# A chain of four transformer blocks on one Trainium2 core: the key projection and its split made one iteration earlier, the key transfers divided between two queues, the sums normalised in five pieces

## The chip, the cores and the metric

The kernel runs on one core of one Trainium2 chip. The time is the device time of the whole program in microseconds; smaller is better. The median of three runs of the kernel before is 7940.8 us (7931.66 to 7952.67). The execution that the profiler recorded took 7947.68 us, of which its span, from the first to the last instruction, is 7946.0 us.

## The reference

The input is a batch of 32 sequences of 100 tokens with 128 channels, a condition vector for each, and a context of 1444 tokens with 128 channels for each. Four blocks follow each other. Blocks 0 and 1 are transformer blocks: self attention, cross attention on the context and an MLP, with scales, shifts and gates from the condition. Block 2 is an attention with one head and a mixture of three experts. Block 3 is a cross attention once more. Three of the four blocks so have the part that the change touches, the cross attention with 16 heads of 8 channels over 1444 keys:

```python
kv_c = _ln(context) @ W_kvc + b_kvc            # block 0: without _ln; block 3: _ln with scale and bias
k_c, v_c = jnp.split(kv_c, 2, axis=-1)         # 16 heads of 8 channels each
c_attn_w = jax.nn.softmax(jnp.einsum('bhqd,bhsd->bhqs', q_c, k_c) * scale, axis=-1)
c_attn_out = jnp.einsum('bhqs,bhsd->bhqd', c_attn_w, v_c)
```

## The kernel before

The program is a row of stages with barriers between them; X (the tokens) and QT (the queries) stay in SBUF. The three stages named cross0, cross1 and cross3 are built by `cross_attend` (L733). cross0 reads the context already turned (channels by tokens, `ctx_t`). cross1 and cross3 read it as tokens, normalise it (`normed=True`) and turn it on TensorE.

Each cross stage is a software pipeline over the 32 batches. Every engine runs the same list of periods, b = -3 to 32 (`run`, L833): four written out, 27 in a hardware loop whose body holds three periods, and the rest written out. A period has 24 units u = 0 to 23, two for each of 12 chunks of 128 keys. In period b

- the maxima of batch b+1 are found: TensorE multiplies keys and queries (L1006, `maxima`), VectorE takes block maxima out of PSUM (L1193), unit by unit; PSUM has two buffers for it, so `maxima(u)` waits until VectorE has finished unit u-2;
- batch b's scores are made (L1050), the exponentials taken by ScalarE (L1140) and summed with the values (L1062); this runs eight units late (LATE), so that the last eight units of batch b-1 stand in units 0 to 7 of period b;
- batch b+2 is prepared (`prep`): in cross1 and cross3 the turning of the tokens (L1020, units 3 to 5), then the key projection (L1029, units 6 to 8; 3 to 5 in cross0) and the value projection (L1037, units 11 to 13). ScalarE takes each out of PSUM (L1109 or L1106, L1115, L1119).

For precision the keys and queries are each split on GpSimd into three bf16 parts (`split`, L497: lines L499, L500, L494, L495, four operations for each third of the keys). SyncE then writes them by DMA into the packed operands: 12 transfers of queries of 12.5 KB (L883) and 12 of keys of 192 KB (L889: six copies of parts times two halves a), each from 64 partitions to 8. The packed buffers kx and qx are three deep; the one that batch b+2 takes is that of batch b-1, which is free once unit 7 of period b has run (`score_ps`, L876). The part buffers kp are one deep: GpSimd starts a period's splits when the packed transfers before have landed (`packed_in`), and `maxima(0)` of TensorE (L1006) waits for the same semaphore one batch further on.

Two rows of maxima go another way: the turned maxima (L1013, u = 1) become a bf16 pair on VectorE (L1199 to L1203), which SyncE writes out and reads back into two rows of qx (L867, L872); the scores from unit 8 on wait for it.

At u = 10 VectorE normalises the sums of batch b-1 in one piece (`finish`, L515). In cross1 and cross3 VectorE computes the statistics of the tokens of batch b+3 (units 11 to 20, L1167, L1174), and GpSimd normalises them (L924 to L936). The context itself is loaded by GpSimd (L911 and L913, or L918 and L919).

In each period SyncE so has, in this order: the rows of maxima, the query transfers, the key transfers. GpSimd has the query split, the token load, the key split, and the normalisation or the channel load. All waits stand in the code as semaphore waits in front of the operation; each queue is worked off in order.

Of the kernel before, what the change touches and what calls it, by code (L numbers as in the profile page):

```python
# [8 lines left out]
ALU = mybir.AluOpType  # L9
# [3 lines left out]
P = 128  # L13
# [66 lines left out]
def build(nc, x, ctx_t, ctx_n, cond_t, weights, cols, rows, const, out, NB, last=99, probe=None):  # L80
    NG = NB // GB
    with ExitStack() as top:
# [15 lines left out]
        ctx_in = top.enter_context(nc.semaphore("ctx_in"))  # L98
        ident = K[:, CONST["ident"][0]:CONST["ident"][1]]
# [414 lines left out]

        def finish(dve, link, o_read, bank, sel, den, b, bv):  # L515
# [217 lines left out]
        def cross_attend(name, kv, bk, bv, loads_before, normed=False, eps=1e-6, modulated=False):  # L733
# [17 lines left out]
            NPACK = (2 + 2 * 2 * TERMS) * 16  # L751
# [29 lines left out]
            with Stage(name) as st:  # L781
# [43 lines left out]
                def exists(kind, u, b):  # L825

                    if not isinstance(b, int):
                        return True
                    if kind == "S":
                        return 0 <= (b if u >= LATE else b - 1) < NB  # L830
                    return 0 <= b < NB if kind == "turn" else -2 <= b < NB - 2

                def run(body):  # L833

                    for b in range(-3, 1):
                        body(b, b % 3)
                    loops = (NB - 4) // 3
# [6 lines left out]
                class Body:  # L844
# [4 lines left out]
                    def __call__(self, b, r):  # L849
                        if isinstance(b, int):  # L850
                            self.step(b, r, 0 <= b - 1, 0 <= b < NB, -1 <= b < NB - 1, -2 <= b < NB - 2, b < NB - 3)
                        else:
                            self.step(b, r, True, True, True, True, True)

                with st.block() as block:
                    @block.sync
                    def _(sp):
# [3 lines left out]
                        def period(b, r, prev, now, nxt, prep, load):  # L861
# [12 lines left out]
                            if prep:  # L874

                                sp.wait_ge(score_ps, at(b * NU))  # L876
                                sp.wait_ge(qparts_ready, at((p + 1) * NQPART))
                                sp.sem_inc(passed, 1)
# [6 lines left out]
                                sp.wait_ge(kparts_ready, at((p + 1) * NKPART))  # L885
                                sp.sem_inc(passed, 1)
# [8 lines left out]
                    def _(pool):  # L895
# [11 lines left out]

                        def load_tokens(t):
                            pool.wait_ge(xnT_ps, at(t * 3))
                            pool.sem_inc(passed, 1)  # L910
                            pool.dma_start(xn[:, 0:CHUNKS - 1, :],  # L911
                                           ctx_n[t, 0:(CHUNKS - 1) * P, :].rearrange("(c p) d -> p c d", p=P)).then_inc(ctx_in, 16)
                            pool.dma_start(xn[:, CHUNKS - 1, :], ctx_n[t, TAIL0:CTX, :]).then_inc(ctx_in, 16)  # L913

                        def load_channels(t):
                            pool.wait_ge(v_ps, at(t * 3))
                            pool.sem_inc(passed, 1)
                            pool.dma_start(xt[:, 0:(CHUNKS - 1) * P], ctx_t[t][:, 0:(CHUNKS - 1) * P]).then_inc(ctx_in, 16)  # L918
                            pool.dma_start(xt[:, (CHUNKS - 1) * P:KW], ctx_t[t][:, TAIL0:CTX]).then_inc(ctx_in, 16)  # L919
# [20 lines left out]
                        def period(b, r, prev, now, nxt, prep, load):  # L940
# [826 lines left out]
```

## Time and profile before

| | |
|---|---|
| median of 3 runs | 7940.8 us |
| the profiled execution | 7947.68 us, span 7946.0 us |
| TensorE matmul busy | 4707.8 us (59%) |
| VectorE busy | 3911.6 us (49%) |
| ScalarE busy | 3066.9 us (39%) |
| GpSimd busy | 2071.1 us (26%) |
| mean granted TensorE clock | 0.747 of full speed |

No engine is busy for more than 59% of the span, so what decides is who waits for whom. The chain that ended last is found by the profile only through the last stage, so the argument below goes by the waits and by one period of each kind of stage in order of time.

### The profile page before, as it was taken

To read this page: it belongs to the slowest core of one execution; us is meant where nothing else is said; L and a number is where in the kernel's file an instruction comes from. 1 tells how busy PE (TensorE), PEld (TensorE's weight loads), DVE (VectorE), ACT (ScalarE), POOL (GpSimd) and SP (SyncE) were. 2 spreads that over 40 slices of the span, in tenths; PEclk is the share of its full clock that TensorE was granted. 3 is DMA by queue.
4 is the path that set the end of the run, shared out by engine and by line. 5 is a ranking of instruction groups with operands and counts; after the bars stand their busy time and mean duration, and the time that the engine had idled before them with its cause. 6 is when DMAs were issued, how large, how long until landed. Compare 5 with 4: busy or idle time off the path is not lost. (4 is left out here: it accounts for less than half of the span.)

```text
span 7946.0 us, 181852 instructions
## 1 busy us (share of the span) xinstructions
PE 4707.8 (59%) x65296; PEld 2908.4 (37%) x65296; DVE 3911.6 (49%) x7508; ACT 3066.9 (39%) x6506; POOL 2071.1 (26%) x2487
## 2 busy tenths in 40 slices
PE   3644566666655453666566565566674566666666
PEld 2322333333332231343343342245552333334333
DVE  2644555555532453565565563222223565566554
ACT  1212455544432111454454453233211455455443
POOL 1112222222200204444444430000003344344440
PEclk6556888888866555888888886677776788888887
DMA  1203333333200102333333330033101333333331
GB/s 28 39 6 67 69 67 66 67 67 68 65 14 1 36 17 43 64 60 66 64 61 65 65 58 11 4 101 97 49 0 28 62 66 61 62 66 61 65 65 23
DMA packets 328430, 406.33 MB, mean 51 GB/s; under 512 B 164916, under 2 KB 232372, under 8 KB 327448
## 3 DMA queue, kind: packets, MB, share of 16 engines
q1 hardware_dynamic: 307736, 320.46, 20.2%
q0 software_dynamic: 19968, 75.51, 3.8%
q8 instruction: 538, 8.81, 0.5%
q14 instruction: 188, 1.54, 0.1%
HBM read 131.28 MB, written 2.25 MB: 17 GB/s over the span
## 5 line engine op out<-in xcount | busy, mean ns | idle before, releaser
L1193 DVE TRANSPOSE_TENSOR_REDUCE cross_block_max<-cross_psum 128x25 f32<-128x800 f32 x2304 | 2292.3, 1007 | 2113.3 <-PE cross_psum L1006 2096.4
L1140 ACT ACTIVATE cross_prob<-cross_psum 128x400 f32<-128x400 f32 x4608 | 2064.5, 501 | 2043.0 <-PE cross_psum L1050 1918.2
L1006 PE MATMUL cross_psum<-cross_q_packed,cross_k_packed 64*128 64x100 bf16 x18432 | 877.6, 219 | 1371.2 <-DMA cross_k_packed<-cross_k_part 1256.1
L1062 PE MATMUL cross_psum<-cross_prob,cross_v_and_ones 128*32 128x200 f32 x18432 | 1150.6, 371 | 87.8 <-issue 46.6
L1050 PE MATMUL cross_psum<-cross_q_packed,cross_k_packed 64*128 64x100 bf16 x18432 | 883.2, 219 | 496.6 <-ACT cross_prob L1140 318.8
L1006 PEld LDWEIGHTS cross_psum<-cross_q_packed,cross_k_packed 64*128 64x128 bf16 x18432 | 583.8, 102 | 1449.7 <-issue 1044.5
L1050 PEld LDWEIGHTS cross_psum<-cross_q_packed,cross_k_packed 64*128 64x128 bf16 x18432 | 515.4, 100 | 1242.2 <-ACT cross_prob L1140 833.0
L1062 PEld LDWEIGHTS cross_psum<-cross_prob,cross_v_and_ones 128*32 128x32 f32 x18432 | 517.8, 117 | 334.0 <-issue 102.5
L1029 PE MATMUL cross_psum<-cross_ctx_channels,cross_w 128*128 128x512 f32 x576 | 362.8, 715 | 72.3 <-ACT cross_k_rest L1115 41.0
L499 POOL CAST cross_q_part<-q_channels 128x100 bf16 (+1 forms) x96 | 25.6, 266 | 1374.5 <-DMA cross_k_packed<-cross_k_part 1374.5
L1037 PE MATMUL cross_psum<-cross_w,cross_ctx_channels 128*128 128x128 f32 x2304 | 338.5, 291 | 27.3 <-ACT cross_v_and_ones L1119 27.3
L495 POOL TENSOR_TENSOR cross_k_part<-cross_k_rest,cross_k_part 128x512 bf16<-128x512 f32 x288 | 333.1, 1157 | 53.1 <-POOL cross_k_part L494 53.1
L500 POOL TENSOR_TENSOR cross_k_rest<-cross_k_rest,cross_k_part 128x512 f32<-128x512 f32 x288 | 333.1, 1157 | 52.2 <-POOL cross_k_part L499 52.2
L924 POOL TENSOR_TENSOR cross_rstd<-cross_var_eps,cross_minus_half 128x12 f32<-128x12 f32 x64 | 147.1, 2298 | 734.8 <-DVE cross_var_eps L1177 734.5
L1115 ACT ACTIVATE cross_k_rest<-cross_psum,bias_columns 128x512 f32<-128x512 f32 x288 | 197.9, 687 | 346.6 <-PE cross_psum L1029 316.4
L1037 PEld LDWEIGHTS cross_psum<-cross_w,cross_ctx_channels 128*128 128x128 f32 x2304 | 284.2, 194 | 82.8 <-ACT cross_v_and_ones L1119 43.2
L695 ACT ACTIVATE self_prob<-self_psum 100x800 f32<-100x800 f32 x128 | 105.4, 836 | 457.8 <-PE self_psum L666 457.8
L1335 PE MATMUL attend_psum<-attend_prob_turned,attend_ctx_tokens 121*128 121x100 f32 (+1 forms) x768 | 170.7, 420 | 157.6 <-DMA attend_ctx_tokens<-in_ctx_n 157.6
L1119 ACT ACTIVATE cross_v_and_ones<-cross_psum 128x512 f32<-128x512 f32 (+1 forms) x288 | 163.8, 569 | 240.7 <-PE cross_psum L1037 240.7
L499 POOL CAST cross_k_part<-cross_k_rest 128x512 bf16<-128x512 f32 x288 | 175.5, 609 | 274.7 <-ACT cross_k_rest L1115 243.4
L245 POOL MEMSET pre_ln_minus_half<- 100x4 f32 x4 | 0.4, 102 | 905.4 <-POOLq L130 905.4
L1335 PEld LDWEIGHTS attend_psum<-attend_prob_turned,attend_ctx_tokens 121*128 121x128 f32 (+1 forms) x768 | 163.0, 325 | 162.9 <-issue 157.5
(212 smaller groups left out, 5894.3 us busy)
## 6 DMA issues: line engine op xcount, KB each, us to landing
cross_k_packed<-cross_k_part SPq DMA_DIRECT2D x1152, 192.0 KB
cross_ctx_tokens<-in_ctx_n POOLq DMA_DIRECT2D x64, 704.0 KB, 5.5
attend_ctx_channels<-in_ctx_t SPq DMA_DIRECT2D x32, 722.0 KB
cross_ctx_channels<-in_ctx_t POOLq DMA_DIRECT2D x32, 704.0 KB, 6.0
attend_ctx_tokens<-in_ctx_n SPq DMA_DIRECT2D x32, 665.5 KB
cross_q_packed<-cross_q_part SPq DMA_DIRECT2D x1152, 12.5 KB
self_q_packed<-self_q_part SPq DMA_DIRECT2D x192, 50.0 KB
self_k_packed<-self_k_part SPq DMA_DIRECT2D x192, 50.0 KB
```

The costliest lines, as they stand in the source:

```text
L495: link(pool.tensor_tensor(parts[2], rest, parts[1], ALU.subtract))
L499: link(pool.tensor_copy(parts[0], value))
L500: link(pool.tensor_tensor(rest, value, parts[0], ALU.subtract))
L1006: mm = pe.matmul(flat[:, o:o + TOK], kx[rn][rows, pr, k0:k0 + P], qx[rn][rows, pr, :], start=True, stop=True, tile_position=(a * SLOT, 0))
L1029: pe.matmul(ps[:, bank_of("K", u, t, r), :], W[:, 0:P], xt[:, t * TBLK:(t + 1) * TBLK], start=True, stop=True).then_inc(k_ps, 1)
L1037: mm = pe.matmul(ps[:, bank, c * P:(c + 1) * P], xt[:, k0:k0 + P], W[:, P:2 * P], start=True, stop=True)
L1050: mm = pe.matmul(ps[:, bank_of("S", u, a, r), i // 2 * TOK:(i // 2 + 1) * TOK], kx[rs][rows, pr, k0:k0 + P], qx[rs][rows, pr, :], start=Tr ...
L1062: mm = pe.matmul(ps[32 * j:32 * j + 32, SUM, half_ * 2 * TOK:(half_ + 1) * 2 * TOK], v[rv][:, c0:c0 + 32], prob[:, k % PROBS, :, j * TOK:( ...
L1115: act.activation(krest[:, t * TBLK:(t + 1) * TBLK], ps[:, bank_of("K", u, t, r), :], ACT.Identity, bias=col(bk)).then_inc(k_ready, 1)
L1140: act.activation(prob[:, k % PROBS, a, :], ps[:, bank_of("S", u, a, r), 0:GT], ACT.Exp, scale=ISQ).then_inc(prob_ready, 1)
L1193: dve.tensor_reduce(bmax[:, u, :], flat[:, base:base + 2 * GT].rearrange("p (k i) -> p k i", i=32), AX.X, ALU.max, apply_transpose=True).t ...
L1335: mm = pe.matmul(ps[:, 6, 0:TOK], xn[0:rows_of[c], c, :], probT[0:rows_of[c], c, :], start=(c == 0), stop=(c == CHUNKS - 1))
```

## The change

The key projection (and in cross1 and cross3 the turning of the tokens ahead of it) is made for batch b+3 instead of b+2, and late in the period: tokens turned in units 18 to 20, keys projected in units 21 to 23 (`T_AT`, `K_AT`; the flag `soon`). The value projection stays where it is. The list of periods starts at b = -4. GpSimd splits the keys of batch b+2 first in its period: three casts, then the rests and second parts, then the third parts, and the queries after them. The 12 key transfers are divided: SyncE issues four (copies 0 and 1, both of part 0), once unit 7 has run and the three casts are done; GpSimd issues eight after its splits, with a semaphore of its own, `rest_in`. The context loads move from GpSimd to the end of SyncE's period. `finish` is cut into five pieces at units 10 to 14. The statistics move to units 2 to 10.

```diff
-            NPACK = (2 + 2 * 2 * TERMS) * 16
+            NPACK = (2 + 2 * TERMS + 2 * 2) * 16
+            NREST = 2 * (TERMS - 2) * 16
...
-            T_AT = (3, 4, 5) if normed else ()
-            K_AT = (6, 7, 8) if normed else (3, 4, 5)
+            T_AT = (18, 19, 20) if normed else ()
+            K_AT = (21, 22, 23)
             V_AT = (11, 12, 13)
-            FINISH_AT = LATE + 2
-            STATS_AT, AGGR_AT = 11, 17
+            FINISH_AT = range(LATE + 2, LATE + 7)
+            STATS_AT, AGGR_AT = 2, 8
+            SP_PACKS = (0, 1)
...
                             if prep:
 
                                 sp.wait_ge(score_ps, at(b * NU))
+                                sp.wait_ge(kparts_ready, at(p * NKPART + 3))
+                                sp.sem_inc(passed, 1)
+                                for j in SP_PACKS:
+                                    for a in range(2):
+                                        sp.dma_start(kx[rp][slot_rows(a, j), :, :],
+                                                     kp[K_PART[j]][a * SLOT:(a + 1) * SLOT, :]).then_inc(packed_in, 16)
                                 sp.wait_ge(qparts_ready, at((p + 1) * NQPART))
...
-                                sp.wait_ge(kparts_ready, at((p + 1) * NKPART))
-                                sp.sem_inc(passed, 1)
-                                for a in range(2):
-                                    for j in range(TERMS):
-                                        sp.dma_start(kx[rp][slot_rows(a, j), :, :],
-                                                     kp[K_PART[j]][a * SLOT:(a + 1) * SLOT, :]).then_inc(packed_in, 16)
+                            if load and normed:
+                                load_tokens(b + 4)
+                            elif soon and not normed:
+                                load_channels(b + 3)
...
                                 pool.wait_ge(packed_in, at(p * NPACK))
+                                pool.wait_ge(rest_in, rest_before + p * NREST)
...
+                                for t, k in enumerate(ks):
+                                    pool.wait_ge(k_ready, at(p * 3 + t + 1))
+                                    pool.sem_inc(passed, 1)
+                                    klink(pool.tensor_copy(kp[0][:, k], krest[:, k]))
+                                for k in ks:
+                                    klink(pool.tensor_tensor(krest[:, k], krest[:, k], kp[0][:, k], ALU.subtract))
+                                    klink(pool.tensor_copy(kp[1][:, k], krest[:, k]))
+                                for k in ks:
+                                    klink(pool.tensor_tensor(kp[2][:, k], krest[:, k], kp[1][:, k], ALU.subtract))
...
+                                pool.wait_ge(score_ps, at(b * NU))
+                                pool.sem_inc(passed, 1)
+                                for j in range(len(SP_PACKS), TERMS):
+                                    pack(j)
...
                                 if u == 0:
                                     pe.wait_ge(packed_in, at((n + 1) * NPACK))
+                                    pe.wait_ge(rest_in, rest_before + (n + 1) * NREST)
```

What the change does to a queue is seen best in the part of cross1 that is written out, where buffer numbers tell the batch. GpSimd before, one period from its first split on (q_part and k_part are the bf16 parts, ctx_tokens the context):

```order
L499 CAST cross1_q_part0<-q_channels 128x100
L500 TENSOR_TENSOR cross1_q_rest<-q_channels,cross1_q_part0 128x100
L494 CAST cross1_q_part1<-cross1_q_rest 128x100
L495 TENSOR_TENSOR cross1_q_part2<-cross1_q_rest,cross1_q_part1 128x100
L911 DMA cross1_ctx_tokens<-in_ctx_n 128x11x128
L913 DMA cross1_ctx_tokens<-in_ctx_n 128x128
L499 CAST cross1_k_part0<-cross1_k_rest 128x512
L500 TENSOR_TENSOR cross1_k_rest<-cross1_k_rest,cross1_k_part0 128x512
L494 CAST cross1_k_part1<-cross1_k_rest 128x512
L495 TENSOR_TENSOR cross1_k_part2<-cross1_k_rest,cross1_k_part1 128x512
L499 CAST cross1_k_part0<-cross1_k_rest 128x512
```

GpSimd now, the same stage, from the last of the key rests on (`L981` is the new key transfer):

```order
L989 TENSOR_TENSOR cross1_k_rest<-cross1_k_rest,cross1_k_part0 128x512
L990 CAST cross1_k_part1<-cross1_k_rest 128x512
L992 TENSOR_TENSOR cross1_k_part2<-cross1_k_rest,cross1_k_part1 128x512 x3
L500 CAST cross1_q_part0<-q_channels 128x100
L501 TENSOR_TENSOR cross1_q_rest<-q_channels,cross1_q_part0 128x100
L495 CAST cross1_q_part1<-cross1_q_rest 128x100
L496 TENSOR_TENSOR cross1_q_part2<-cross1_q_rest,cross1_q_part1 128x100
L981 DMA cross1_k_packed2<-cross1_k_part0 8x8x1536 x2
L981 DMA cross1_k_packed2<-cross1_k_part1 8x8x1536 x4
L981 DMA cross1_k_packed2<-cross1_k_part2 8x8x1536 x2
L953 TENSOR_TENSOR cross1_rstd<-cross1_var_eps,cross1_minus_half 128x12
L956 TENSOR_TENSOR cross1_mean_rstd<-cross1_mean_var,cross1_rstd 128x12
```

The query split stands behind the whole key split, the token load is gone from the queue, and eight key transfers stand between the splits and the normalisation.

SyncE before, in the same stage, from the last query transfer of batch 1 to the first of batch 2:

```order
L883 DMA cross1_q_packed1<-cross1_q_part0 8x8x100
L889 DMA cross1_k_packed1<-cross1_k_part0 8x8x1536 x3
L889 DMA cross1_k_packed1<-cross1_k_part1 8x8x1536 x2
L889 DMA cross1_k_packed1<-cross1_k_part2 8x8x1536
L889 DMA cross1_k_packed1<-cross1_k_part0 8x8x1536 x3
L889 DMA cross1_k_packed1<-cross1_k_part1 8x8x1536 x2
L889 DMA cross1_k_packed1<-cross1_k_part2 8x8x1536
L867 DMA cross1_shift_flat<-cross1_shift_parts 50x2x32
L872 DMA cross1_q_packed0<-cross1_shift_flat 2x400 x4
L880 DMA cross1_q_packed2<-cross1_zeros 2x800 x2
L883 DMA cross1_q_packed2<-cross1_q_part0 8x8x100
```

SyncE now, the same stretch:

```order
L927 DMA cross1_q_packed1<-cross1_q_part0 8x8x100
L890 DMA cross1_ctx_tokens<-in_ctx_n 128x11x128
L892 DMA cross1_ctx_tokens<-in_ctx_n 128x128
L906 DMA cross1_shift_flat<-cross1_shift_parts 50x2x32
L911 DMA cross1_q_packed0<-cross1_shift_flat 2x400 x4
L920 DMA cross1_k_packed2<-cross1_k_part0 8x8x1536 x4
L924 DMA cross1_q_packed2<-cross1_zeros 2x800 x2
L927 DMA cross1_q_packed2<-cross1_q_part0 8x8x100
```

The queue has four key transfers in place of twelve, they stand ahead of the queries, and the context load stands behind the queries.

## Rows read from the trace of the kernel before

**Rows 1.** Waits of the whole span: us in total, times, longest us.

```profile
POOL cross_q_part L499 <- DMA cross_k_packed<-cross_k_part: 1374.5, 92, 31.3
PE cross_psum L1006 <- DMA cross_k_packed<-cross_k_part: 1256.1, 95, 32.5
...
PE cross_psum L1050 <- issue: 172.5, 33, 9.8
```

**Rows 2.** L1199 by stage: count, ns min/median/max, first and last start.

```profile
L1199 DVE TENSOR_REDUCE cross_minus_max<-cross_psum x32: 243/244/283, 685.0 to 2244.8; 50x32 f32<-50x128 f32 x32
...
L1199 DVE TENSOR_REDUCE cross_minus_max<-cross_psum x32: 243/244/283, 3163.9 to 4818.8; 50x32 f32<-50x128 f32 x32
...
L1199 DVE TENSOR_REDUCE cross_minus_max<-cross_psum x32: 243/245/283, 6187.5 to 7841.8; 50x32 f32<-50x128 f32 x32
```

**Rows 3.** TensorE, timeline of cross0: start, us, line, [idle <- releaser].

```profile
1402.59 0.52 PE L1006 MATMUL cross_psum<-cross_q_packed,cross_k_packed 64*128 64x100 bf16 x8 [17.35 <-DMA cross_k_packed<-cross_k_part]
...
1436.69 0.35 PE L1050 MATMUL cross_psum<-cross_q_packed,cross_k_packed 64*128 64x100 bf16 x8
1452.13 0.52 PE L1006 MATMUL cross_psum<-cross_q_packed,cross_k_packed 64*128 64x100 bf16 x8 [15.09 <-DMA cross_k_packed<-cross_k_part]
```

**Rows 4.** SyncE's queue in the same period.

```profile
1414.94 1.30 SPq L880 DMA_DIRECT2D cross_q_packed<-cross_zeros  x2
1416.28 7.87 SPq L883 DMA_DIRECT2D cross_q_packed<-cross_q_part  x12
1424.38 8.55 SPq L889 DMA_DIRECT2D cross_k_packed<-cross_k_part  x12
```

**Rows 5.** GpSimd in the same period.

```profile
1402.72 0.27 POOL L499 CAST cross_q_part<-q_channels 128x100 bf16 x1 [28.46 <-DMA cross_k_packed<-cross_k_part]
...
1404.16 0.38 POOL L495 TENSOR_TENSOR cross_q_part<-cross_q_rest,cross_q_part 128x100 bf16<-128x100 f32 x1 [0.18 <-POOL cross_q_part L494]
1408.86 0.61 POOL L499 CAST cross_k_part<-cross_k_rest 128x512 bf16<-128x512 f32 x1 [4.33 <-ACT cross_k_rest L1115]
...
1420.62 1.16 POOL L495 TENSOR_TENSOR cross_k_part<-cross_k_rest,cross_k_part 128x512 bf16<-128x512 f32 x1 [0.18 <-POOL cross_k_part L494]
1425.01 0.55 POOL L918 DMA_DIRECT2D cross_ctx_channels<-in_ctx_t  x1 [3.23 <-PE cross_psum L1037]
```

**Rows 6.** Stretches of it: us, busy of each engine, granted clock, DMA share, GB/s.

```profile
1402.00:1406.00 4.00, 3.41 (x49) 2.00 (x51) 2.56 (x5) 0.90 (x2) 1.28 (x4) 0.50 0.00 0
...
1434.00:1438.00 4.00, 2.62 (x70) 1.52 (x60) 3.97 (x5) 3.10 (x8) 0.00 (x0) 1.00 0.55 113
1442.00:1446.00 4.00, 0.00 (x0) 0.00 (x0) 0.00 (x0) 0.00 (x0) 0.00 (x0) 0.50 0.52 125
```

**Rows 7.** Issues: KB each, median us to landing.

```profile
cross_ctx_channels<-in_ctx_t POOLq DMA_DIRECT2D x1, 704.0 KB, 6.0
```

**Rows 8.** TensorE in cross1.

```profile
3587.45 0.24 PE L1006 MATMUL cross_psum<-cross_q_packed,cross_k_packed 64*128 64x100 bf16 x1 [8.28 <-issue]
...
3596.02 0.52 PE L1006 MATMUL cross_psum<-cross_q_packed,cross_k_packed 64*128 64x100 bf16 x8 [5.56 <-DMA cross_k_packed<-cross_k_part]
...
3634.46 0.35 PE L1050 MATMUL cross_psum<-cross_q_packed,cross_k_packed 64*128 64x100 bf16 x8
3650.18 0.52 PE L1006 MATMUL cross_psum<-cross_q_packed,cross_k_packed 64*128 64x100 bf16 x8 [15.36 <-DMA cross_k_packed<-cross_k_part]
```

**Rows 9.** GpSimd in cross1.

```profile
3659.95 1.16 POOL L911 DMA_DIRECT2D cross_ctx_tokens<-in_ctx_n  x1 [7.83 <-PE cross_psum L1020]
...
3686.68 2.30 POOL L924 TENSOR_TENSOR cross_rstd<-cross_var_eps,cross_minus_half 128x12 f32<-128x12 f32 x1 [11.34 <-DVE cross_var_eps L1177]
...
3694.90 1.04 POOL L936 TENSOR_TENSOR cross_ctx_tokens<-cross_ctx_tokens,cross_mean_rstd 128x512 f32<-128x512 f32 x1
```

**Rows 10.** VectorE in cross1, at the turn of the loop.

```profile
3697.36 1.22 DVE L1185 TENSOR_REDUCE cross_chunk_max<-cross_block_max 128x50 f32<-128x600 f32 x1 [8.04 <-issue]
```

**Rows 11.** TensorE at the start of cross0.

```profile
631.11 0.85 PE L1006 MATMUL cross_psum<-cross_q_packed,cross_k_packed 64*128 64x100 bf16 x16 [32.51 <-DMA cross_k_packed<-cross_k_part]
```

More of the change, by code:

```diff
@@ L98, in build @@
         ctx_in = top.enter_context(nc.semaphore("ctx_in"))
+        rest_in = top.enter_context(nc.semaphore("rest_in"))
         ident = K[:, CONST["ident"][0]:CONST["ident"][1]]
@@ L513, in build, with finish_part @@
         NFIN = 6
+        def finish_part(dve, link, o_read, bank, sel, den, b, bv, part):
+            half = bank[:, 0:NHALF * 2 * TOK].rearrange("p (u a q) -> p u a q", u=NHALF, a=2)
+            if part == 0:
+                link(dve.tensor_scalar(sel[:, :, :], half[:, :, 0, :], mask[:, 0:1], None, ALU.mult))
+                link(dve.scalar_tensor_tensor(sel[:, :, :], half[:, :, 1, :], mask[:, 1:2], sel[:, :, :], ALU.mult, ALU.add))
+                dve.sem_inc(o_read, 1)
+            elif part == 1:
+                link(dve.stream_shuffle(den[:, :, :], sel[:, :, :], DEN_ROWS))
+            elif part == 2:
+                link(dve.reciprocal(den[:, :, :], den[:, :, :]))
+            elif part == 3:
+                link(dve.tensor_tensor(sel[:, :, :], sel[:, :, :], den[:, :, :], ALU.mult))
+            else:
+                c0 = COLS[bv][0]
+                link(dve.tensor_tensor(AT[:, :, bass.ds(b * TOK, TOK)], sel[:, :, :],
+                                       C[:, c0:c0 + NHALF].rearrange("p (u o) -> p u o", o=1).to_broadcast([P, NHALF, TOK]), ALU.add))
         def finish(dve, link, o_read, bank, sel, den, b, bv):
@@ L830, in exists @@
                         return 0 <= (b if u >= LATE else b - 1) < NB
-                    return 0 <= b < NB if kind == "turn" else -2 <= b < NB - 2
+                    return 0 <= b < NB if kind == "turn" else -2 <= b < NB - 2 if kind == "V" else -3 <= b < NB - 3
                 def run(body):
-                    for b in range(-3, 1):
+                    for b in range(-4, 1):
                         body(b, b % 3)
-                    loops = (NB - 4) // 3
+                    loops = (NB - 5) // 3
                     with body.eng.Fori(0, loops) as i:
@@ L938, in normalise, with period @@
                                                    ALU.subtract).then_inc(xn_ready, 1)
-                        def period(b, r, prev, now, nxt, prep, load):
+                        def period(b, r, prev, now, nxt, prep, soon, load):
                             p = b + 2
@@ L948, in period @@
                                 assert qlink.n == NQPART
[L949 to L960 removed]
+                                pool.wait_ge(score_ps, at(b * NU))
+                                pool.sem_inc(passed, 1)
+                                for j in range(len(SP_PACKS), TERMS):
+                                    pack(j)
+                            if soon and normed:
                                 normalise(b + 3)
[L962 to L963 removed]
                         run(Body(pool, period))
@@ L977, in bank_empty @@
                                 kind, u, k = RING[i]
[L978 removed]
+                                if exists(kind, u, b) or b < -4:
                                     break
@@ L1177, in statistics, with period @@
                                 dve.tensor_scalar(ve[:, :], mv[:, :, 1], eps, None, ALU.add).then_inc(var_ready, 1)
-                        def period(b, r, prev, now, nxt, prep, load):
+                        def period(b, r, prev, now, nxt, prep, soon, load):
                             n = b + 1
```

110 lines of the change are left out of this document (53 added, 57 removed).

## The prediction

> **What bounds the kernel now.** I read the page first: no engine is busy for more than 59% of the span, so the time goes into waits. The waits of the whole span [rows 1] name one: before line L1006, the first maxima of a period, TensorE waits 95 times for the key transfers, 1256.1 us in all, 13.2 us each. GpSimd waits for the same transfers 92 times, 1374.5 us. Line L1199 runs once a period [rows 2], so its first and last start give the mean distance of two periods, 31 distances a stage: (2244.8 - 685.0)/31 = 50.3 us in cross0, 53.4 us in cross1 and 53.4 us in cross3. These 93 distances are 4869 us of the 7946.
>
> Then one period of cross0 in order of time [rows 3]. It starts at 1402.59; its last scores end at 1436.69 + 0.35 = 1437.04, after 34.45 us; then nothing runs until the key transfers land and the next starts at 1452.13. SyncE [rows 4] may write the packed buffer 12.35 us into the period (1414.94, unit 7 has run), needs 9.2 us to issue 14 query transfers, and begins with the keys at 1424.38. From there to the landing are 27.75 us, of which the issue is 8.55. While they move, the engines stand still and the DMA engines are busy to only 0.52 to 0.55 of sixteen [rows 6]. GpSimd [rows 5] had split the queries in 1.8 us (1402.72 to 1404.54) and the keys in 12.9 (1408.86 to 1421.78). In cross1 [rows 8] the same picture: 3596.02 to 3634.81 is work, 38.8 us, then a wait of 15.36.
>
> **The change part by part.** *Keys one iteration ahead.* When a period begins, its keys already lie in SBUF. GpSimd starts to split once the previous transfers have landed and needs the same 12 operations: three casts of 0.79 us with their gaps, then 10.5 us, then 1.8 for the queries. What cannot move is the buffer: it is free only about 12 us into the period. So SyncE starts four key transfers near 12 us, GpSimd eight near 15 us, instead of twelve at 21.8 us.
>
> *Twelve transfers on one queue become four and eight.* A GpSimd transfer of keys does not occur in the trace. The nearest rows for its issue are 0.55 us (L918, [rows 5]) and 1.16 us (L911, [rows 9]). A key transfer has fewer rows at its source than either load, so I take 0.6: 4.8 us for eight, done at about 20 us. The data take 27.75/12 = 2.3 us each in one queue. If nothing overlaps, the stream ends at 12 + 27.75 = about 40; if GpSimd's go beside SyncE's, at about 20 + 10 = 30. I take 33, near the second, since half of the DMA engines' time is free [rows 6]; that is within a period of 33 to 37 us, so the keys then cost almost no wait. The Trainium skill, in "DMA: Bandwidth & Descriptors", section "Issuing engines are not separate DMA queues", speaks against the change here: transfers issued from several engines run on the same sixteen DMA engines and interleave, and only issue time is saved. By it alone the end would be near 40. The same page, section "Why a DMA increments its semaphore by 16 and not by 1", says that a transfer from 64 partitions to 8 uses 8 DMA engines, always the lowest ones for SyncE, and consecutive ones from a moving cursor for GpSimd; the share of 0.52 [rows 6] agrees with the first half, and no row shows the second.
>
> *Queries behind the keys.* They are split at about 15 us, and SyncE issues them in 9.2 us, to 24. They land before 30 and hold nobody. In the stages with tokens the load behind them waits for unit 20 (about 29 us) and has until unit 2 of the next period, about 10 us, for a landing of about 6 [rows 7]. It is hidden; if that cover fails, VectorE stands in unit 2 and with it everything.
>
> *The context load of cross0.* This one closes a loop. Keys projected in unit 21 need the channels, whose load stands on SyncE behind the queries, whose split stands behind the key split, which needs the keys of the period before. Its length: three units with projections and their eviction, about 6 us (34.45/24 = 1.44 each, 2 with a projection); a cast 0.8; 10.5; 1.8; the queries 9.2; issue and landing 0.5 + 6.0 [rows 7]. Sum 34.8. The work of a period is 34.45 less the slow clock, below: 33.4. So the load becomes the bound of cross0, at about 35.
>
> *The loop of cross1 and cross3.* Key split 0.8 + 10.5, queries 1.8, eight issues 4.8, normalisation of the tokens 9.26 (3686.68 to 3695.94, [rows 9]), then a turning 1.4 and the projections 6: 34.6 us. That is below the work, so the work bounds.
>
> *Clock.* In the first 4 us after a wait the granted clock is 0.50, which is 1.2 GHz, after 15 us without a matmul; at 1434 to 1438 it is 1.00, 2.4 GHz [rows 6]. Without the wait TensorE should keep the higher level. It was busy for 3.41 us of the first 4, so the gain is at most 1.7 us there and at least none; I take 1.0 in cross0 and 1.5 in cross1 and cross3, where the slow stretch also holds a turning. Work: 33.4 and 37.3 us.
>
> *Five pieces of the finish, and the statistics moved.* The same instructions run in other units. The finish filled VectorE while ScalarE held the units up with value evictions; I cost both at nothing (0 to 0.5 us a period gained). The cover is the spare time of VectorE in units 10 to 14; without it, it costs what it cost before.
>
> *Waits for instructions.* The loop body is long, and some waits are marked "issue". On L1050 alone they are 172.5 us, 33 times [rows 1]. At the turn of the loop VectorE stands 8.04 us for it [rows 10]; 3587.45 shows 8.28 us on TensorE [rows 8]. Now most of this lies beside the wait for keys and costs little. That cover goes: 172.5/93 = 1.9 us a period, and 27 turns of the loop with some 5 us of VectorE's or ScalarE's own, 135/93 = 1.5. I add 3.4 us to each period. The bounds are 0 (the transfers are over when the loop turns, and fetches are quick) and 6.
>
> *Sum.* cross0: 50.3 - (35 + 3.4) = 11.9 us, times 31 = 369. cross1 and cross3: 53.4 - (37.3 + 3.4) = 12.7, times 62 = 787. The start of a stage: the first maxima waited 32.51 us for the first keys (631.11, [rows 11]), the next period began 52 us later (L1199 at 685.0); 8 and 17 us less, 25 for each of three stages, 75. Together 1231. The profiled execution took 7947.7 us around a span of 7946.0 and is 7 us above the median of the runs. 7947.7 - 1231 - 7 = 6710 us.
>
> **The rivals.** *The DMA engines bound.* The stream of twelve transfers takes its 27.75 us wherever it is issued, from 12 us on; with landing and part of the stalls the period is 42 in all stages: 31 x 8.3 + 62 x 11.4 + 75 = 1039, so 6900 us. For it: 2.3 us a transfer at full throttle of one queue. Against: the share of 0.52. This is also the time that the skill's section on issuing engines would give.
>
> *GpSimd's issues are dear.* With 1.16 us each [rows 9] the loop of cross1 is 34.6 + 4.5 = 39.1, with stalls 42.5: 62 x 10.9 + 369 + 75 = 1120, so 6820.
>
> *The stalls vanish.* 93 x 3.4 = 316 less: 6395 us. For it: the end of a period is now free of key transfers. Against: they also occur in the middle of a period.
>
> *Slower.* GpSimd's eight issues stand in the loop of cross1 and cross3 between split and normalisation. The period is 29.8 + 8x for an issue of x us, and passes 53.4 at x = 2.95. With x = 4 it is 61.8, 8.4 x 62 = 521 us more, cross0 unchanged: about 8400 us. The place would be GpSimd, which TensorE awaits at unit 18. Against: no transfer on that queue took over 1.2 us.
>
> *It does not do what it says.* The buffer of the packed keys may make the moved split wait as before. But the split needs only the parts, not the packed buffer, so this has little weight.
>
> **How the numbers follow.** Forecast as summed 0.50 (by itself 6560 to 6860), DMA bound 0.17, dear issues 0.14, stalls gone 0.12, slower 0.04, no effect 0.03. The range reaches from near the stalls' end to above the DMA case with its stalls in full: 6440 to 7060. A measurement of this kernel tells 0.3% from no change, 24 us. Faster 0.93, same 0.03, slower 0.04.
>
> **What would show it.** In the profile after: L1199's distances near 38 and 41 us; the wait of TensorE for key transfers under 200 us in total; a granted clock above 0.85 in the cross stages; TensorE in cross0 waiting for the channel load in unit 21; GpSimd's key transfers at 0.6 us each; a DMA share above 0.6 when both queues run. "Issue" waits on TensorE, VectorE and ScalarE stay and now delay the next period. I am wrong if key waits remain at over 3 us a period, if GpSimd's issues take over 2 us, or if periods stay above 44 us.

## The result, and the profile after

The kernel after takes 7478.38 us (median of 4 runs, 7465.23 to 7490.76), the kernel before, run beside it, 7946.16 us (four runs; the 7940.8 above is the median of three of them): ratio 0.9413, 95% interval 0.9392 to 0.9435. It is faster by 468 us where 1231 were forecast; the time lies far above the forecast's range. The profiled execution took 7465.23 us around a span of 7463.4; the mean granted clock is 0.775 (before 0.747).

The line of the turned maxima, L1240 now, gives the periods as [rows 2] did: (2219.0 - 689.0)/31 = 49.4 us in cross0 (before 50.3), 46.7 in cross1 and 46.6 in cross3 (before 53.4). Count, ns min/median/max, first and last start, one row a stage:

```profile
L1240 DVE TENSOR_REDUCE cross_minus_max<-cross_psum x32: 243/245/282, 689.0 to 2219.0; 50x32 f32<-50x128 f32 x32
L1240 DVE TENSOR_REDUCE cross_minus_max<-cross_psum x32: 243/245/283, 3123.0 to 4571.4; 50x32 f32<-50x128 f32 x32
L1240 DVE TENSOR_REDUCE cross_minus_max<-cross_psum x32: 242/245/283, 5921.0 to 7366.9; 50x32 f32<-50x128 f32 x32
```

The 93 distances are 4424 us where the forecast had 3714, so 710 of the missing 768 us lie there. All that is not in the distances shrank by 3079 - 3041 = 38 us, not by 75, which is another 37; the rest is the difference between profiled runs and medians. The waits of TensorE for the key transfers, 1256.1 us in [rows 1], are gone (2.0 us). In their place stand these, of the whole span:

```profile
PE cross_psum L1091 <- issue: 246.5, 68, 9.4
PE cross_psum L1070 <- DMA cross_ctx_channels<-in_ctx_t: 240.1, 28, 35.2
```

All "issue" waits of TensorE in the cross stages (L1103, L1047 and others beside L1091) are 571 us now, 152 of them; before they were 257 us, 59. "Issue" means that the profile shows nothing that the engine waited for. These waits are spread evenly: between the first and the last turned maxima of a stage they are 193 us in cross0, 192 in cross1 and 186 in cross3, some 6 us a period. In cross0 the channel load comes on top, 162 us in the same stretch. The page's lines on the queues (packets, MB, share of 16 engines) tell what the DMA engines do, before:

```profile
q1 hardware_dynamic: 307736, 320.46, 20.2%
q0 software_dynamic: 19968, 75.51, 3.8%
```

and after:

```profile
q1 hardware_dynamic: 362008, 244.96, 18.1%
q0 software_dynamic: 61440, 151.24, 16.3%
```

The bytes are the same 396 MB; the time that they take of the sixteen engines went from 24.0% of 7946.0 us to 34.4% of 7463.4, from 1907 to 2567 us. One period of cross0, the stretches by engine, clock, DMA share and GB/s as in [rows 6]:

```profile
1612.00:1616.00 4.00, 2.75 (x57) 1.87 (x57) 3.76 (x5) 2.78 (x7) 0.00 (x0) 1.00 1.06 125
...
1628.00:1632.00 4.00, 0.00 (x0) 0.00 (x0) 0.00 (x0) 0.00 (x0) 0.00 (x0) 0.50 0.60 106
...
1636.00:1640.00 4.00, 4.00 (x35) 1.73 (x34) 1.02 (x1) 1.48 (x3) 0.61 (x1) 0.50 0.01 4
```

With both queues the share doubles against [rows 6] (0.52 to 1.06) and the bytes do not: 125 GB/s both times. The share adds up the time that packets took, so it can come out above 1. A packet of SyncE's keys (3072 bytes) took 0.23 us at the median of the whole trace before and 0.35 now; GpSimd's packets (6144 bytes) take 0.78. The timeline of SyncE's queue, of GpSimd and of TensorE in the same period:

```profile
1603.50 3.13 SPq L920 DMA_DIRECT2D cross_k_packed<-cross_k_part  x4
...
1608.79 13.72 SPq L927 DMA_DIRECT2D cross_q_packed<-cross_q_part  x12
1622.85 0.37 SPq L897 DMA_DIRECT2D cross_ctx_channels<-in_ctx_t  x1
...
1607.00 4.46 POOL L981 DMA_DIRECT2D cross_k_packed<-cross_k_part  x8 [0.79 <-PE cross_psum L1091]
...
1634.13 2.07 PE L1070 MATMUL cross_psum<-cross_ctx_channels,cross_w 128*128 128x512 f32 x2 [7.89 <-DMA cross_ctx_channels<-in_ctx_t]
...
1643.93 1.15 POOL L989 TENSOR_TENSOR cross_k_rest<-cross_k_rest,cross_k_part 128x512 f32<-128x512 f32 x1 [0.19 <-POOL cross_k_part L987]
```

The twelve query issues take 13.72 us where [rows 4] had 7.87 for the same twelve, and the channels are there 11.3 us after their issue.

### The profile page after: what moved, and what is told of

It is laid out like the page before. It is cut to its first block and busy times, and to the rows that moved or that the text cites. A ratio compares the mean times of both kernels' runs of the same rounds, so it can differ in the third digit from the quotient of the medians.

```text
span 7463.4 us, 182234 instructions
## 1 busy us (share of the span) xinstructions
PE 4740.0 (64%) x65296; PEld 2933.9 (39%) x65296; DVE 3939.8 (53%) x7508; ACT 3069.9 (41%) x6506; POOL 2368.6 (32%) x3063
## 5 line engine op out<-in xcount | busy, mean ns | idle before, releaser
L1103 PE MATMUL cross_psum<-cross_prob,cross_v_and_ones 128*32 128x200 f32 x18432 | 1161.7, 371 | 246.4 <-issue 156.2
L1091 PE MATMUL cross_psum<-cross_q_packed,cross_k_packed 64*128 64x100 bf16 x18432 | 884.2, 218 | 592.5 <-ACT cross_prob L1181 302.6
L1091 PEld LDWEIGHTS cross_psum<-cross_q_packed,cross_k_packed 64*128 64x128 bf16 x18432 | 514.2, 99 | 1270.9 <-ACT cross_prob L1181 853.4
L1047 PE MATMUL cross_psum<-cross_q_packed,cross_k_packed 64*128 64x100 bf16 x18432 | 873.8, 218 | 157.5 <-issue 105.5
L1103 PEld LDWEIGHTS cross_psum<-cross_prob,cross_v_and_ones 128*32 128x32 f32 x18432 | 521.8, 117 | 497.4 <-issue 195.9
L1047 PEld LDWEIGHTS cross_psum<-cross_q_packed,cross_k_packed 64*128 64x128 bf16 x18432 | 590.0, 102 | 272.7 <-issue 191.4
L1070 PE MATMUL cross_psum<-cross_ctx_channels,cross_w 128*128 128x512 f32 x576 | 387.6, 760 | 305.7 <-DMA cross_ctx_channels<-in_ctx_t 240.1
L981 POOL DMA_DIRECT2D cross_k_packed<-cross_k_part x768 | 432.7, 570 | 166.6 <-issue 80.2
L1078 PE MATMUL cross_psum<-cross_w,cross_ctx_channels 128*128 128x128 f32 x2304 | 368.1, 307 | 82.8 <-issue 59.8
L1078 PEld LDWEIGHTS cross_psum<-cross_w,cross_ctx_channels 128*128 128x128 f32 x2304 | 309.1, 208 | 142.3 <-issue 95.5
L989 POOL TENSOR_TENSOR cross_k_rest<-cross_k_rest,cross_k_part 128x512 f32<-128x512 f32 x288 | 333.6, 1158 | 52.3 <-POOL cross_k_part L990 34.8
L1061 PE MATMUL cross_psum<-constants,cross_ctx_tokens 128*128 128x128 f32 x768 | 159.5, 343 | 198.0 <-POOL cross_ctx_tokens L965 169.2
L1070 PEld LDWEIGHTS cross_psum<-cross_ctx_channels,cross_w 128*128 128x128 f32 x576 | 100.7, 219 | 390.1 <-DMA cross_ctx_channels<-in_ctx_t 145.1
## 6 DMA issues: line engine op xcount, KB each, us to landing
cross_k_packed<-cross_k_part POOLq DMA_DIRECT2D x768, 192.0 KB, 12.6
cross_k_packed<-cross_k_part SPq DMA_DIRECT2D x384, 192.0 KB
cross_q_packed<-cross_q_part SPq DMA_DIRECT2D x1152, 12.5 KB
```

Source lines behind the costliest of these rows:

```text
L981: pool.dma_start(kx[(r + 2) % 3][slot_rows(a, j), :, :], kp[K_PART[j]][a * SLOT:(a + 1) * SLOT, :]).then_inc(rest_in, 16)
L989: klink(pool.tensor_tensor(krest[:, k], krest[:, k], kp[0][:, k], ALU.subtract))
L1047: mm = pe.matmul(flat[:, o:o + TOK], kx[rn][rows, pr, k0:k0 + P], qx[rn][rows, pr, :], start=True, stop=True, tile_position=(a * SLOT, 0))
L1070: pe.matmul(ps[:, bank_of("K", u, t, r), :], W[:, 0:P], xt[:, t * TBLK:(t + 1) * TBLK], start=True, stop=True).then_inc(k_ps, 1)
L1078: mm = pe.matmul(ps[:, bank, c * P:(c + 1) * P], xt[:, k0:k0 + P], W[:, P:2 * P], start=True, stop=True)
L1091: mm = pe.matmul(ps[:, bank_of("S", u, a, r), i // 2 * TOK:(i // 2 + 1) * TOK], kx[rs][rows, pr, k0:k0 + P], qx[rs][rows, pr, :], start=Tr ...
```

## The experiments

Periods in us, each worked out from the first and last start of the turned maxima. A ratio is to the kernel before as it ran beside that kernel (7933.93 to 7948.22 us). c_small_keys and m_half_keys leave out part of the key bytes and so compute wrong scores:

| kernel | time us | ratio [95%] | cross0 | cross1 | cross3 |
|---|---|---|---|---|---|
| before | 7946.16 | | 50.3 | 53.4 | 53.4 |
| after | 7478.38 | 0.9413 [0.9392, 0.9435] | 49.4 | 46.7 | 46.6 |
| a_load_pool | 7432.21 | 0.9366 [0.9346, 0.9386] | 48.2 | 46.8 | 46.7 |
| b_all_sp | 7440.88 | 0.938 [0.9364, 0.9395] | 51.5 | 44.0 | 44.6 |
| c_small_keys | 6646 (one run) | | 35.9 | 39.4 | 40.7 |
| d_pieces | 7911.38 | 0.9973 [0.996, 0.9986] | 50.2 | 52.6 | 53.1 |
| e_order | 7372.9 | 0.9293 [0.9278, 0.9309] | 43.7 | 47.2 | 47.2 |
| f_sp_loadpool | 7267.32 | 0.9155 [0.9136, 0.9175] | 46.6 | 44.1 | 44.6 |
| h_share_alone | 7802.46 | 0.9834 [0.9815, 0.9853] | 49.4 | 51.6 | 52.1 |
| k_query_pool | 7365.76 | 0.9279 [0.9259, 0.93] | 47.2 | 45.5 | 45.6 |
| m_half_keys | 6618.0 (one run) | | 36.1 | 39.3 | 40.4 |

**Only the channel load back on GpSimd (after):**

```diff
-                            elif soon and not normed:
-                                load_channels(b + 3)      # SyncE
+                            elif soon:
+                                load_channels(b + 3)      # GpSimd, behind its key transfers, semaphore chan_in
```

> The changed kernel with one part undone: the channel load of cross0 stands on GpSimd again, behind its eight key transfers. Theory 1 (the loop through SyncE's queries holds cross0 at 50 us): the load no longer waits for the 15.7 us in which SyncE issues queries, only for 4.5 us of key issues; the loop is 9 + 11 + 1.8 + 0.6 + 4.5 + a landing of 11 to 14 = 38 to 41, the period of cross0 falls from 49.5 to 41 to 44, and the whole to 7200 to 7310 us. Theory 2 (the load lands when the key transfers end, wherever it is issued): the landing grows by what the issue gains, periods stay at 48 to 50, 7440 to 7490 us.

Measured: theory 2's period of 48 to 50; the whole is 8 us under its range. cross0 falls by 1.2 us only. The load is issued about 11 us after the first key transfer instead of 19 (1632.51 against 1621.44 in one period, 1622.85 against 1603.50 before the edit), but takes 15.0 us (median) to land instead of 7.0. Leaving SyncE's queue frees it of the queries, not of the traffic.

**Sharing undone (after, all twelve key transfers on SyncE, ahead of the queries):**

```diff
-            SP_PACKS = (0, 1)
+            SP_PACKS = range(TERMS)
...
-                                for j in range(len(SP_PACKS), TERMS):
-                                    pack(j)
```

> The changed kernel with the sharing undone: all twelve key transfers on SyncE, ahead of the queries, keys still projected one iteration ahead. Theory 1 (a second queue gives no bandwidth to these transfers): the twelve still take 25 to 28 us from their first issue to the landing, the same as with two queues; what gets worse is only the order, as the queries and the channel load stand behind them: cross0 54 to 58 us, cross1 and cross3 within 2 us of the 46.7 of the changed kernel, the whole 7600 to 7850. Theory 2 (the second queue brings the transfers forward): the keys land 8 us later than with two queues, cross1 and cross3 wait for them and take 52 or more, the whole over 7900.

Measured: faster than either theory had it, since 7440.88 us lies under both ranges and cross0 takes 51.5 us, not 54 to 58. The core of theory 1 holds: from the start of a period's first key packet to the end of its last are 26.1 us (median of the periods). cross1 and cross3 gain 2.7 and 2.0 us a period, and the "issue" waits of TensorE are back at 257.5 us. cross0 loses 2.1, because the channel load now stands behind the issue of everything (TensorE waits 455.4 us for it, 32 times).

**Only one eighth of each key row transferred (after; the scores so use wrong keys):**

```diff
-  kx[rp][slot_rows(a, j), :, :],         kp[K_PART[j]][a * SLOT:(a + 1) * SLOT, :]
+  kx[rp][slot_rows(a, j), :, 0:KW // 8], kp[K_PART[j]][a * SLOT:(a + 1) * SLOT, 0:KW // 8]   # both queues
```

> The changed kernel with only an eighth of each row in the key transfers (the same number of transfers and descriptors rows, 24 KB each; most of the packed keys are left as they were set at the start). Theory 1 (TensorE's waits marked issue, 6 us a period, are fetches of its instructions that stand behind the key data in the DMA engines): these waits fall under 1.5 us a period, SyncE issues the twelve queries in 8 us instead of 13.7, the load of cross0 lands in 6; cross0 takes 35 to 37 us a period, cross1 and cross3 38 to 40, the whole 6500 to 6650. Theory 2 (the fetches are slow by themselves, since the loop body does not fit): the waits stay at 5 us or more, cross1 and cross3 at 44 or more, and the whole at 7000 or more.

Measured: every instruction of the change is there, only the bytes are not. The periods are 35.9, 39.4 and 40.7 where the prediction had 38.4, 40.7 and 40.7, and "issue" waits are 93.9 us, 1.0 us a period. That cross3 meets the prediction is partly luck: it had added 3.4 us of stalls, so its work term, 37.3, was too low. Theory 1 holds for cross0 and the whole, and misses cross3 by 0.7 us. The twelve query issues take 7.87 us again, and the channels land in 3.7. So what missed the forecast comes with the key bytes.

**Five pieces alone (before, with `finish_part` at units 10 to 14):**

```diff
-            FINISH_AT = LATE + 2
+            FINISH_AT = range(LATE + 2, LATE + 7)
```

> The kernel before with one part of the change alone, the sums normalised in five pieces. Theory 1 (it costs and gains nothing, as VectorE has time to spare there and the key transfers end the period anyway): within 0.3% of before. Theory 2 (TensorE was held by the long piece): 0.5 us a period, 45 us, 0.6% faster.

Measured: 0.27% less (interval 0.14% to 0.4%), some 20 us, mostly in cross1 (52.6 us a period against 53.4). Small, but not nothing.

**Order on one queue (f_sp_loadpool below, with SyncE's eight other key transfers behind the queries):**

```diff
-            SP_PACKS = range(TERMS)
+            SP_PACKS = (0, 1)
...     after the query transfers:
+                                for j in range(len(SP_PACKS), TERMS): ...   # key transfers on SyncE
```

> Keys projected one iteration ahead, all transfers of keys and queries on SyncE in the order four keys, twelve queries, eight keys; the channel load of cross0 on GpSimd. Theory 1 (the twelve key transfers are one stream of 25 to 28 us whoever issues them, what can be won is its start and what stands behind it; a second queue with large packets only stretches the fetches of instructions): queries no longer land behind the keys, the stream ends 40 us into the period; cross0 41 to 44 us, cross1 and cross3 41.5 to 43.5, the whole 7000 to 7150. Theory 2 (queries between keys stretch the stream by their issue time of 9 us): 45 to 48 us in all stages, 7350 to 7450.

Measured: theory 1 in cross0, theory 2 in the others and in the whole. It has the best cross0 of the kernels that transfer all keys (43.7; the channels land in 5.1 us), but 47.2 in cross1 and cross3, where TensorE waits for keys again, 551.1 us, 77 times.

**Keys ahead, no sharing, channel load on GpSimd (b_all_sp and a_load_pool together):**

```diff
-            SP_PACKS = (0, 1)
+            SP_PACKS = range(TERMS)
...     and on GpSimd instead of SyncE:
+                            elif soon:
+                                load_channels(b + 3)
```

> As the kernel with all twelve keys on SyncE ahead of the queries, but the channel load of cross0 on GpSimd. Theory 1: the load of cross0 no longer stands behind keys and queries and lands 28 to 32 us into the period; what bounds cross0 is then the landing of the queries behind the keys, 43 to 46 us against 50.4; cross1 and cross3 unchanged at 44.0 and 44.6; the whole 7230 to 7310. Theory 2 (the load lands only when the keys have): cross0 stays at 49 or more, 7400 or more.

Measured: the fastest of all that compute the whole result, 211 us under the kernel after, and in theory 1's range; cross0, 46.6, is just above its 43 to 46. cross1 is at 44.1. What TensorE waits for, whole span (and 189.9 us for the channels in cross0):

```profile
PE cross_psum L1040 <- DMA cross_q_packed<-cross_q_part: 247.9, 62, 10.4
```

SyncE's queue and TensorE in one period of cross1:

```profile
3779.38 9.55 SPq L913 DMA_DIRECT2D cross_k_packed<-cross_k_part  x12
...
3790.40 13.23 SPq L920 DMA_DIRECT2D cross_q_packed<-cross_q_part  x12
...
3811.22 0.52 PE L1040 MATMUL cross_psum<-cross_q_packed,cross_k_packed 64*128 64x100 bf16 x8 [6.16 <-DMA cross_q_packed<-cross_q_part]
```

From the first key issue to the landing of the last queries behind them are 31.8 us; the issue starts some 13 us into the period (its turned maxima are at 3768.91, some 3 us after its start), when the last key split has ended (3779.28; unit 7 had its maxima at 3775.54). 31.8 + 13 is the period of 44 to 45 us: this kernel is bound by its stream of transfers in cross1 and cross3. The loop closes through GpSimd, whose next key split waits for the landing of these queries 86 times (1703.4 us in all), as the part buffers are one deep. No run tried part buffers two deep.

**Sharing alone (before, the keys at their old place, four on SyncE and eight on GpSimd):**

```diff
-                                    for j in range(TERMS):     # SyncE
+                                    for j in range(2):
...     GpSimd, behind its splits:
+                                for j in range(2, TERMS):
+                                    for a in range(2): pool.dma_start(...).then_inc(rest_in, 16)
```

> The kernel before with one part of the change alone: four key transfers on SyncE and eight on GpSimd, at the old place in the period. Here most of the stream runs while the engines stand still, so it shows what a second queue gives by itself. Theory 1 (no bandwidth): from the first issue to the landing 24 to 28 us as before, periods within 2 us of 50.3 and 53.4, the whole 7800 to 8050. Theory 2 (the two queues use different DMA engines and add up): the stream takes 15 to 19 us, periods are 6 to 9 us shorter, the whole 7100 to 7350.

Measured: 1.7% faster, as theory 1 had it. By the packets in the traces, from the start of a period's first key packet to the end of its last are 26.8 us before (median of the periods), 26.2 in f_sp_loadpool, 25.1 here and 24.9 in the kernel after: the second queue takes 1 to 2 us off the stream. TensorE's wait for keys falls from 1256.1 to 321.9 us, but most of it comes back as "issue" (961 us in all). The waits of the span:

```profile
PE cross_psum L1017 <- issue: 484.6, 45, 30.9
```

A stretch of a period of cross0 with both queues under way:

```profile
1456.00:1460.00 4.00, 0.00 (x0) 0.00 (x0) 0.00 (x0) 0.00 (x0) 0.00 (x0) 0.51 0.98 111
```

And TensorE after it:

```profile
1465.01 0.89 PE L1073 MATMUL cross_psum<-cross_prob,cross_v_and_ones 128*32 128x200 f32 x8 [12.29 <-issue]
```

At 1456 to 1460 no engine computes and sixteen DMA engines are taken, at 111 GB/s: the second queue adds share and next to no bandwidth.

**Queries on GpSimd (f_sp_loadpool, the 14 query transfers moved behind the splits):**

```diff
-                                sp.wait_ge(qparts_ready, ...); 14 x sp.dma_start(qx[rp] ...)
+                                pool.wait_ge(score_ps, at(b * NU))
+                                14 x pool.dma_start(qx[(r + 2) % 3] ...).then_inc(query_in, 16)
```

> The kernel f_sp_loadpool (keys one iteration ahead, all 12 key transfers on SyncE, channel load on GpSimd), with the 14 query transfers moved from SyncE behind the keys to GpSimd behind its splits. Theory 1 (long transfers on a second queue are what hurts; the queries are short): the queries land while the keys are under way, TensorE's wait for them (247.9 us, 62 times) goes, and the period of cross1 and cross3 falls from 44.1 and 44.6 towards the end of the key stream, 42 us; about 7150 us. Theory 2 (any transfer of a second queue waits among the keys' packets and stretches what runs beside it): the queries land as late as before, TensorE's fetches get slower, and the time is 7270 or more; in cross0 the channel load and the queries share GpSimd's queue, so its period of 46.6 does not fall.

Measured: 98 us slower than f_sp_loadpool; neither expectation held in full. TensorE's wait ahead of a period does fall, from 247.9 to 85.1 us. But the queries' issue stands ahead of the normalisation on GpSimd, and now TensorE waits for tokens, 90 times instead of 8:

```profile
PE cross_psum L1062 <- POOL cross_ctx_tokens L958: 289.1, 90, 45.2
```

In cross0 TensorE's wait for the channels, on the same queue, goes from 189.9 to 260.0 us. What the forecast had feared of eight key issues in GpSimd's loop, fourteen query issues do in part.

**Half of each key row (f_sp_loadpool; the second half of the keys is old):**

```diff
-  kx[rp][slot_rows(a, j), :, :],         kp[K_PART[j]][a * SLOT:(a + 1) * SLOT, :]
+  kx[rp][slot_rows(a, j), :, 0:KW // 2], kp[K_PART[j]][a * SLOT:(a + 1) * SLOT, 0:KW // 2]
```

> The kernel f_sp_loadpool with only one half of each key row transferred (the scores of the second half use old keys). Theory 1 (the period is the place where the key stream may start, 12 us, plus the stream and the queries behind it): the stream is 14 us, it ends near 30 us, no wait for queries is left, and the periods are those of the work: about 37 in cross0 and 41 in cross1 and cross3, 6700 us. Theory 2 (key bytes cost by slowing the instruction fetches of TensorE, in proportion to their number): half of the distance from 44.1 to 40.7, so 42.4 us in cross1 and cross3, with issue waits after the first maxima between 84 and 132 us.

Measured: 36.1, 39.3 and 40.4, about as with one eighth, and "issue" waits of 92.5 us. The key stream takes 11.9 us where it took 26.2. Theory 1 is right in kind and 82 us too high; theory 2 is out. The cost is not in proportion to the bytes: below some length between a half and the whole the stream ends before anybody asks for it, and the periods are those of the work.

## Why the prediction was wrong

The step that failed is the one on the overlap of the transfers: "since half of the DMA engines' time is free [rows 6]". The share of 0.52 was read as room for a second stream. It was not: two queues take 1.06 of sixteen engines and move the same 125 GB/s. The end of the keys, for which the sentence was used, came near the forecast all the same. What it cost lay in the terms beside the stream, which were left at their unloaded durations (query issues 9.2 us, landing of the channels 6.0, stalls 3.4): 11.0 us a period in cross0, 6.0 in cross1 and 5.9 in cross3, 31 x 22.9 = 710 us of the 768.

The rule weighed there, from the Trainium skill's "DMA: Bandwidth & Descriptors", "Issuing engines are not separate DMA queues", says that transfers of several issuing engines share the same 16 DMA engines. The trace agrees: h_share_alone moves 111 GB/s at a share of 0.98 with everything else at rest. The rival built beside it, "the DMA engines bound" at 42 us and 6900 us, named the right resource, yet its mechanism (a period ends late because its transfers do) is seen only where one queue has them all: for the queries behind the keys in f_sp_loadpool, for the keys in e_order. In the kernel after it worked by another way, and at 46.7 us.

*Keys ahead: the wait went, and the time is near by luck.* In the period shown, which begins at 1593.70, the stream ran from 1604 to 1629, from about 10 us into the period to 35; forecast was 33. It began 2 us earlier than the 12 assumed and took 25 us, not 21: two errors against each other. TensorE waits 2.0 us in all for keys of GpSimd. GpSimd's issues cost 0.563 us each (0.6 forecast), so "dear issues" and "slower" are out.

*The loop of the context load, 34.8 us: the right loop, three of its terms far off.* In the period above, from GpSimd's first key rest at 1593.92 to the next at 1643.93, it is 50.0 us. Splits 12.3 (forecast 10.5 + 1.8). Queries, from 1606.21 to the channel issue at 1622.85, 16.6 (9.2): their issue beside full DMA engines is dear. Issue and landing to 1634.13, 11.3 (6.5). Projections and casts 9.8 (6.8), since TensorE had stood and runs at a granted clock of 0.50, 1.2 GHz, from 1628 to 1640: two projection matmuls take 2.07 us there and 1.13 at 1591.10. 7.4 + 4.8 + 3.0 = 15.2 us above the 34.8. The 3.4 us that the forecast added for stalls lie inside these terms, and the mean period is 49.4, so cross0 missed by 11.0. c_small_keys shows two of these terms without most of the key bytes: the twelve issues at 7.87 and the landing at 3.7 us.

*Cross1 and cross3: the loop was right, the "issue" term mis-sized.* I had added 3.4 us a period, with a bound of 6. TensorE alone has 571/93 = 6.1; with short key rows 93.9/93 = 1.0 (m_half_keys 92.5). What they do is seen in one period of cross1, on TensorE's timeline

```profile
3952.79 0.24 PE L1091 MATMUL cross_psum<-cross_q_packed,cross_k_packed 64*128 64x100 bf16 x1 [4.73 <-issue]
```

and in the stretches around it:

```profile
3950.00:3954.00 4.00, 1.00 (x19) 0.68 (x20) 0.55 (x1) 0.90 (x2) 0.00 (x0) 0.61 0.54 74
3954.00:3958.00 4.00, 3.94 (x49) 2.34 (x44) 1.66 (x3) 1.77 (x4) 0.00 (x0) 0.54 0.50 62
```

A stall of 4.73 us in the middle of the period, and then the clock is at 0.54: TensorE pays twice. In cross1 it was busy for 1032.61 us at a mean clock of 0.89, in m_half_keys for 956.71 at 0.97, which is 75.9/31 = 2.4 us a period. Its "issue" waits there are 192.0 and 26.1 us, which is 5.4 a period. Clock and stalls come to 7.8 us, and the difference of the two periods, 46.7 - 39.3, is 7.4. By the pairs of kernels: from after to b_all_sp, 2.7 us of cross1 belong to the sharing; from b_all_sp to m_half_keys, 4.7 to the length of the stream (they differ in the channel load too, but only cross0 has it).

*What ends the "issue" waits.* The profile's page lists a queue of its own for instructions, 540 packets of 16 KB in the kernel after. In the 4.73 us of the wait above (3948.06 to 3952.79) one of them is under way, for 2.5% of sixteen engines' time, 1.9 us:

```profile
q8 instruction: 1, 0.02, 2.5%
```

It ends at 3951.43, and TensorE goes on 1.36 us later. In the kernel after, all 114 "issue" waits of TensorE of more than 2 us in the cross stages contain the end of such a packet, and end 1.2 to 2.2 us after it (median 1.67). At times shifted by 5 to 43 us, 52% of stretches of the same lengths contain one. b_all_sp has 60 such waits and c_small_keys 24, all with a packet's end inside; in h_share_alone it is 110 of 114. So these waits are for fetches of instructions. The packets that end them take 1.8 us at the median in the kernel after and 1.3 in the other two; more than by that, the time grows by the number of fetches that come too late.

*Clock.* I expected above 0.85; it is 0.85 in cross0, 0.89 and 0.90 in the others (before 0.82, 0.83, 0.83). Only the kernels with fewer key bytes brought 0.96 to 0.97.

*Five pieces.* Forecast 0 to 0.5 us a period; d_pieces shows 0.1, 0.7 and 0.2 in cross0, cross1 and cross3: in cross1 a little above the bound.

*Stage starts.* 75 us forecast, 38 measured. In cross0 nothing was gained: its first turned maxima come at 689.0, 4 us later than before, and TensorE's first wait for channels is 35.2 us (before 27.9). From the last turned maxima of a stage to the first of the next are 15 and 19 us less, from the last of cross3 to the end 8 less.

What stays open: why the transfers from 64 partitions to 8 stay near 125 GB/s, whoever issues them. It may be the eight partitions that are written, or the source; no run separated them. That the fetches come late because of the key transfers follows from the runs ("issue" waits of 571 us with two long streams, 257 with one in b_all_sp and 290 in f_sp_loadpool, 93 with short rows); by which way they are held up is not shown. Not settled either is the exact cause of the slow query issues. The second queue is not needed for them: the longest took 7.5 us in the kernel after and 6.6 in f_sp_loadpool, against 1.7 with half rows. The move of the statistics was not run alone.

## What to carry to other kernels

A DMA share of one half during a transfer is no proof of free bandwidth: look whether GB/s has risen anywhere with the share, and test a second queue alone before summing with it. When long transfers are moved beside the work, everything that goes through the same engines (small transfers, their issue, other loads, instruction fetches) must be priced again at their loaded durations, and in a loop through several such terms the errors add up. Here it was worth keeping the early keys and taking back the sharing and the move of cross0's channel load: f_sp_loadpool is 8.5% under the kernel before, the kernel after 5.9%.

## What the runs showed of the hardware

- Two queues together had a share of 0.98 to 1.06 at 111 to 125 GB/s in the stretches shown with both streams under way; one queue had 0.52 at 125. With the change but all twelve on SyncE (f_sp_loadpool) the engines' time is 27.4% of 7261.5, 1990 us, against 2567.
- One issue of a 12.5 KB query transfer, 609 ns at the median, took up to 7476 ns on SyncE in the kernel after, 6595 in f_sp_loadpool and 1689 in m_half_keys; in the kernel before the longest was 1756.
- With the key rows halved, the mean granted clock of the cross stages was 0.96 to 0.97 (f_sp_loadpool 0.85, 0.91, 0.91), without any change to TensorE's instructions.
- Each of the 114 "issue" waits of TensorE over 2 us in the cross stages of the kernel after ended 1.2 to 2.2 us after the end of a 16 KB packet of the instruction queue.
- GpSimd's own issue can stand too: between query transfers of k_query_pool it stood idle 7 times, 75.1 us in all, marked "issue".
